# Eight-head softmax attention rewritten in strips of 32 channels, with the scores made twice

### Which function is being tuned?

```python
h = h + L0_ffn(layernorm(h), ...)

def L0_ffn(x, ...):
    q = (x @ Wq + bq).reshape(b, s, H, HD)
    k = (x @ Wk + bk).reshape(b, s, H, HD)
    v = (x @ Wv + bv).reshape(b, s, H, HD)
    scores = einsum('bqhd,bkhd->bhqk', q, k) / sqrt(HD)
    attn = softmax(scores, axis=-1)
    o = einsum('bhqk,bkhd->bqhd', attn, v).reshape(b, s, d) @ Wo + bo
    h = layernorm(x + o) * ln1_g + ln1_b
    ...   # gate by h, one expert for each frame
```

### What was edited?

Heads are taken in strips of 32 channels: a strip holds two heads of 16. Queries and keys are kept twice, once with the odd heads' channels at zero and once with the even heads'. The scores are made first as queries x keys, from 32 channels for each of the four strips into four PSUM banks ("max"), and one VectorE instruction takes the four maxima. These negated maxima are put in an unused channel of each strip, turned by six transposes, and added to the queries ("shift"); the keys have a one in that channel. The scores are then made a second time as keys x queries ("exp"), already less the maximum, two strips at a time into one pair of banks and for 186 (HQ) queries; ScalarE makes the exponentials of two strips and two key tiles in one instruction. What it writes is what the values are multiplied with ("pv"), and a second set of matmuls with a column mask of ones gives the sums. Divisions are by exp of minus the logarithm on ScalarE. The masked queries on GpSimd, the transposes of the probabilities and their copies are gone; the layernorms subtract a mean on VectorE; the biases of the values and of the output are folded into one vector ahead of the stage. The loop over sequences is unrolled. The order of the parts is written out for all engines in one list:

```diff
...
+        def key_tiles(u):
+
+            d = u % 3
+            return ((d, 0), (d, 1)) if d < 2 else ((0, 2), (1, 2))
+
+        def in_tile(j):
+            return min(P, T - j * P)
+
+        def ex_of(u, r0, r1):
+
+            a = (u % 3 * STRIPS + r0) * 2 * HQ
+            return s_buf("ex", u // 3, 2)[:, a:a + (r1 - r0) * 2 * HQ]
+
+        def softmax_parts():
+
+            for n in range(-2, SEQ + 2):
+                yield from there_only(
+                    ("exp", n, 0, 0), ("pv", n - 1, 5, 0), ("turn", n - 2), ("max", n + 1, 1), ("exp", n, 0, 1),
+                    ("pv", n - 1, 5, 1), ("mean", n + 2),
+                    ("exp", n, 1, 0), ("heads", n - 1, 1), ("max", n + 1, 2), ("exp", n, 1, 1), ("pv", n, 0, 0),
+                    ("var", n + 2), ("pv", n, 0, 1),
+                    ("exp", n, 2, 0), ("wo", n - 1), ("pv", n, 1, 0), ("x1", n + 2), ("max", n + 1, 3), ("exp", n, 2, 1),
+                    ("pv", n, 1, 1), ("square", n - 1),
+                    ("exp", n, 3, 0), ("keys", n + 2), ("pv", n, 2, 0), ("max", n + 1, 4), ("exp", n, 3, 1),
+                    ("pv", n, 2, 1), ("queries", n + 2),
+                    ("exp", n, 4, 0), ("heads", n, 0), ("var5", n - 1), ("max", n + 1, 5), ("exp", n, 4, 1),
+                    ("pv", n, 3, 0), ("values", n + 1), ("pv", n, 3, 1),
+                    ("shift", n + 1), ("exp", n, 5, 0), ("norm5", n - 1), ("pv", n, 4, 0), ("exp", n, 5, 1),
+                    ("max", n + 2, 0), ("pv", n, 4, 1))
+                if n == 5:
+                    yield "place", 0
+
+        def there_only(*parts):
+            return [p for p in parts if 0 <= p[1] < SEQ]
...
+            def strip(r):
+                return slice(r * ROW, (r + 1) * ROW)
+
+            def score_groups(what, n, u, h):
+                if what == "max":
+                    qt, par = u // 2, u % 2
+                    if u > 0:
+                        pe.wait_ge(sem("maxes"), n * GROUPS + u)
+                    else:
+                        if n > 0:
+                            pe.wait_ge(sem("shifted"), n)
+                        for name in ("keys_even", "keys_odd", "queries_even", "queries_odd"):
+                            pe.wait_ge(sem(name), n + 1)
+                    q, k, m = of_pair("q", n)[:, par, :], of_pair("k", n)[:, par, :], in_tile(qt)
+                    for r in range(STRIPS):
+                        last = project(ps[r][0:m, 0:T], q[strip(r), qt * P:qt * P + m], k[strip(r), 0:T])
+                    last.then_inc(sem("scores"), 1)
+                else:
+                    done = (n * GROUPS + u) * 2 + h
+                    if (u, h) == (0, 0):
+                        pe.wait_ge(sem("shifted"), n + 1)
+                    if done > 0:
+                        pe.wait_ge(sem("exp"), done)
+                    a = HALVES[u // 3]
+                    for x, (par, j) in enumerate(key_tiles(u)):
+                        q, k, m = of_pair("q", n)[:, par, :], of_pair("k", n)[:, par, :], in_tile(j)
+                        for i in range(2):
+                            r = 2 * h + i
+                            last = project(ps[4 + i][0:m, x * HQ:(x + 1) * HQ], k[strip(r), j * P:j * P + m],
+                                           q[strip(r), a:a + HQ])
+                    last.then_inc(sem("key_scores"), 1)
+
+            def weighted(n, u, x):
+                par, j = key_tiles(u)[x]
+                m = in_tile(j)
+                if x == 0:
+                    pe.wait_ge(sem("exp"), (n * GROUPS + u) * 2 + 2)
                     if u == 0:
+                        pe.wait_ge(sem("values"), n + 1)
+                    if u % 3 == 0 and (n, u) != (0, 0):
+                        pe.wait_ge(sem("head_log"), 2 * n + u // 3)
+                        pe.wait_ge(sem("heads"), 2 * n + u // 3)
+                for r in range(STRIPS):
+                    v = (j * HEADS + 2 * r + par) * ROW
+                    mm(ps[6][strip(r), 0:HQ], vz_of(n)[0:m, v:v + ROW], ex_of(u, r, r + 1)[0:m, x * HQ:(x + 1) * HQ],
+                       start=(u % 3 == 0 and x == 0), stop=(u % 3 == 2 and x == 1), skip_group_check=True)
+                for r in range(STRIPS):
+                    last = mm(ps[6][strip(r), HQ:2 * HQ], K("pair_ones")[0:m, par * ROW:(par + 1) * ROW],
+                              ex_of(u, r, r + 1)[0:m, x * HQ:(x + 1) * HQ], start=False,
+                              stop=(u % 3 == 2 and x == 1), skip_group_check=True)
+                if x == 1:
+                    last.then_inc(sem("pv"), 1)
...
+                elif what == "shift":
+                    pe.wait_ge(sem("maxes"), (n + 1) * GROUPS)
                     for par in range(2):
+                        for qt in range(TILES):
+                            m = in_tile(qt)
+                            last = nc.tensor.transpose(ps[par][:, qt * P:qt * P + m],
+                                                       s_buf("nm", 2 * qt + par, 2 * TILES)[0:m, :],
+                                                       K("ident")[0:m, 0:m])
+                    last.then_inc(sem("max_turned"), 1)
...
+                if what == "exp":
+                    u, h = at
+                    m = in_tile(key_tiles(u)[1][1])
+                    act.wait_ge(sem("key_scores"), (n * GROUPS + u) * 2 + h + 1)
+                    if n > 0:
+                        act.wait_ge(sem("pv"), (n - 1) * GROUPS + u + 1)
+                    go(ex_of(u, 2 * h, 2 * h + 2)[0:m, :].rearrange("p (r c) -> p r c", r=2),
+                       psum[0:m, 4 * 512:6 * 512].rearrange("p (r c) -> p r c", r=2)[:, :, 0:2 * HQ], ACT.Exp,
+                       scale=HD ** -0.5).then_inc(sem("exp"), 1)
...
+                elif what == "heads":
+                    done = 2 * n + at[0]
+                    act.wait_ge(sem("pv"), n * GROUPS + 3 * at[0] + 3)
+                    if done > 0:
+                        act.wait_ge(sem("heads"), done)
+                    go(s_buf("rec"), ps[6][:, HQ:2 * HQ], ACT.Ln).then_inc(sem("head_log"), 1)
+                    act.wait_ge(sem("head_log"), done + 1)
+                    go(s_buf("rec"), s_buf("rec"), ACT.Exp, scale=-1.0).then_inc(sem("head_rec"), 1)
...
+                if what == "max":
+                    u = at[0]
+                    qt, par = u // 2, u % 2
+                    m = in_tile(qt)
+                    dve.wait_ge(sem("scores"), n * GROUPS + u + 1)
+                    if u == 0 and n > 0:
+                        dve.wait_ge(sem("max_turned"), n)
+                    spare = s_buf("nm", u, 2 * TILES)[0:m, :].rearrange("p (r c) -> p r c", c=ROW)
+                    spare = spare[:, :, HD if par == 0 else 0]
+                    nc.vector.tensor_reduce(spare, psum[0:m, 0:4 * 512].rearrange("p (r c) -> p r c", r=4)[:, :, 0:T], AX_X,
+                                            ALU.max, negate=True).then_inc(sem("maxes"), 1)
+                elif what == "shift":
+                    dve.wait_ge(sem("max_turned"), n + 1)
+                    q = of_pair("q", n)[:, :, 0:T]
+                    tt(q, psum[:, 0:2 * 512].rearrange("p (r c) -> p r c", r=2)[:, :, 0:T], q, ALU.add)\
+                        .then_inc(sem("shifted"), 1)
...
-            def unit(n, l, u):
-                if u < UNITS:
-                    dve.wait_ge(sem("scores"), n * UNITS + u + 1)
-                    nc.vector.tensor_reduce(big[:, nm + u % 8:nm + u % 8 + 1], ps[u % 3][:, 0:T], AX_X, ALU.max,
-                                            negate=True).then_inc(sem("nmax"), 1)
-                there, n2, l2, u2 = earlier(n, l, u, 2)
-                if there and u2 % 2 == 0:
-                    dve.wait_ge(sem("prob_turned"), n2 * UNITS + u2 + 1)
-                    if u2 >= 8 or not isinstance(n2, int) or n2 > 0:
-                        dve.wait_ge(sem("pv"), n2 * UNITS + u2 - 7)
-                    nc.vector.tensor_copy(big[:, pt + u2 % 8 * TP:pt + (u2 % 8 + 1) * TP], ps[3 + u2 % 2][:, 0:TP])\
-                        .then_inc(sem("probT0"), 1)
-
...
-            with pool.Fori(0, SEQ // 2) as i:
-                for l in range(2):
-                    pool.wait_ge(sem("queries"), 2 * i + l + 1)
-                    nc.gpsimd.tensor_tensor(s_buf(l, "qm").rearrange("p (h c) -> p h c", c=TP),
-                                            s_buf(l, "q").unsqueeze(1).to_broadcast([P, HEADS, TP]),
-                                            qscale[:, :].unsqueeze(2).to_broadcast([P, HEADS, TP]),
...
```

More of the change, by code:

```diff
@@ L146, in audio_tower @@
     G1, G4 = SEQ // L1, SEQ // L4
[L147 removed]
+    STRIPS = P // ROW
+    HALVES = (0, T - HQ)
+    GROUPS = 6
     BIG = 43136
@@ L222, in audio_tower @@
[L222 to L264, removed]
-            a, b = c2.at[name]
-            return big[:, FREE + l * c2.n + a:FREE + l * c2.n + b]
+        c2 = Columns(FREE)
+        EX = 3 * STRIPS * 2 * HQ
+        for name, w in (("x1", 4 * TP), ("q", 3 * 2 * TP), ("k", 3 * 2 * TP), ("vz", 2 * TILES * HEADS * ROW),
```

(194 more changed lines are left out.)

211 lines of the change are left out of this document (51 added, 160 removed).

### Where does the old version spend its time?

One profiled execution on the slowest core, in us unless ns is written; L12 is line 12 of the kernel. 1 busy time (PEld: TensorE's weight loads), 2 busy tenths in 40 slices (PEclk: granted clock), 3 DMA queues, 4 the chain that ended last, 5 costly groups with the idle time before them and its releaser, 6 DMA issues.

```text
span 1510.5 us, 32681 instructions
## 1 busy us (share of the span) xinstructions
PE 1285.6 (85%) x12240; PEld 828.5 (55%) x12241; DVE 833.8 (55%) x1788; ACT 689.3 (46%) x1440; POOL 295.2 (20%) x310
## 2 busy tenths in 40 slices
PE   5789797689999999699968988888898886999992
PEld 3455464356666666357635555545555554666661
DVE  3786876345555565434455656646665644333335
ACT  3454453356666666334333545444454542333330
POOL 1220202021101114022051212111133414203206
PEclk9899998889999999789968999989999997999995
DMA  6000000120000000012140000000001001112203
GB/s 248 17 1 1 0 1 0 64 118 2 2 0 0 1 1 22 17 54 61 51 188 2 18 6 14 18 17 2 18 6 36 12 12 48 58 42 66 59 28 90
DMA packets 38053, 52.92 MB, mean 35 GB/s; under 512 B 4368, under 2 KB 32016, under 8 KB 36528
## 3 DMA queue, kind: packets, MB, share of 16 engines
q1 hardware_dynamic: 33328, 41.82, 8.2%
q0 software_dynamic: 4608, 9.45, 2.2%
HBM read 33.98 MB, written 17.27 MB: 34 GB/s over the span
## 4 chain that ended last, share of the span: by engine, by line
PE 69%; DVE 15%; ACT 5%; issue 5%; POOL 3%; DMA 1%; SPq 0%; DVEq 0%; POOLq 0%; ACTq 0%
PE ps L654 36%; PE ps L951 6%; PE ps L826 4%; PE ps L941 3%; PE ps L1119 3%; PE ps L842 3%; PE ps L998 2%; POOL big L587 2%; DVE big L1908 2%; PE ps L1116 2%; PE ps L755 1%; DVE big L1929 1%; DVE big L1926 1%; PE ps L752 1%; PE ps L738 1%
## 5 line engine op out<-in xcount | busy, mean ns | idle before, releaser
L654 PE MATMUL ps<-big 16*64 16x64 f32 (+4 forms) x3840 | 377.5, 295 | 20.7 <-DVE big L1699 6.5
L654 PE MATMUL ps<-big,cst 128*128 128x376 f32 (+3 forms) x416 | 169.4, 531 | 60.0 <-ACT big L1168 20.2
L654 PEld LDWEIGHTS ps<-big 16*64 16x64 f32 (+2 forms) x3840 | 163.2, 145 | 96.0 <-issue 83.1
L1238 ACT ACTIVATE big<-ps,big 128x371 f32<-128x371 f32 x192 | 109.5, 572 | 106.1 <-DVE big L1528 106.1
L1528 DVE TENSOR_REDUCE big<-ps 128x1 f32<-128x371 f32 x192 | 104.2, 543 | 68.5 <-PE ps L654 67.7
L654 PEld LDWEIGHTS ps<-big,cst 128*128 128x128 f32 x416 | 76.7, 208 | 119.1 <-issue 36.4
L587 POOL DMA_INDIRECT big<-slot_y,slot_no x72 | 68.2, 947 | 256.9 <-DMA slot_y<-big 236.1
L654 PE MATMUL ps<-big,lay 128*128 128x376 f32 x256 | 102.5, 538 | 12.4 <-DVE big L1929 7.4
L1908 DVE TENSOR_TENSOR big<-ps,cst 128x768 f32<-128x768 f32 x64 | 58.3, 954 | 98.3 <-PE ps L654 98.3
L951 PE MATMUL ps<-big 128*128 x832 | 110.5, 276 | 2.3 <-DVE big L1718 1.0
L826 PEld LDWEIGHTS ps<-cst,big 128*128 128x128 f32 x576 | 74.2, 143 | 63.5 <-issue 31.6
(11 more groups left out here) (215 smaller groups left out, 2245.0 us busy)
## 6 DMA issues: line engine op xcount, KB each, us to landing
big<-slot_x SPq DMA_DIRECT2D x26, 256.0 KB
slot_y<-big SPq DMA_DIRECT2D x26, 256.0 KB, 2.3
lay<-in_lay SPq DMA_DIRECT2D x8, 581.0 KB, 3.6
slot_x<-h_all SPq DMA_DIRECT2D x4, 1024.0 KB, 13.3
big<-in_w SPq DMA_DIRECT2D x2, 2048.0 KB, 10.5
big<-in_xcol SPq DMA_DIRECT2D x8, 289.8 KB
big<-in_b SPq DMA_DIRECT2D x1, 2048.0 KB, 17.1
big<-in_wa SPq DMA_DIRECT2D x1, 2048.0 KB, 7.3
```

The costliest lines, as they stand in the source:

```text
L654: return mm(out, w, x, start=True, stop=True)
L1238: go(big[:, pa + u % 4 * TP:pa + u % 4 * TP + T], ps[u % 3][:, 0:T], ACT.Exp, bias=big[:, nm + u % 8:nm + u % 8 + 1], accum_out=s_buf(l, " ...
```

### How fast was the old version?

| | before |
|---|---|
| time, median of 3 runs | 1508.18 us |
| time of the profiled execution, and its span | 1512.31 us, 1510.5 us |
| TensorE matmul busy | 1285.6 us (85%) |
| TensorE weight load busy | 828.5 us (55%) |
| VectorE busy | 833.8 us (55%) |
| ScalarE busy | 689.3 us (46%) |
| GpSimd busy | 295.2 us (20%) |
| granted TensorE clock, mean | 0.923 |

### What happened to the run time?

Faster: a run takes 2.6% less time than it did.

The changed kernel took 1470.03 us (median of 4 runs, 1466.74 to 1475.56) against 1509.43 us for the kernel before (median of 4). The ratio is 0.9744, 95% interval 0.9708 to 0.978. The time lies inside the forecast range, 7 us above the forecast.

A forecast was written before the change was run, and what follows sets the result against it. TensorE was taken to bound the softmax stage. 57 us saved over eight sequences, less some 12 us given back at the first, made net about 45 us off 1509.43: 1463 us predicted, range 1430 to 1508.

The forecast's parts named there:

- The new attention does with strips side by side what took 27.7 us: Softmax stage, TensorE: four 32-channel strips overlap, so attention takes 20.6 us a sequence, 7.1 less, 57 us over eight.
- the strongest way to a slower kernel that was named: Softmax stage: strips of 128 output columns do not overlap; 12 us more per sequence, about 1610 us; slower had chance 0.12.
- A group of turned scores: Second scores on TensorE: twelve groups a sequence, each two rounds of 186 columns, 12 x 0.63 = 7.6 us.
- projections and stalls: Rest of each sequence in the softmax stage beside the old attention's 27.7 us: about 11 us.
- ScalarE's and VectorE's new instructions are hidden: Softmax stage: exponentials at most 1.14 us, four maxima at most 2.16; twelve rounds, 21 us, hidden under TensorE's other work.
- The first sequence must make all its maxima before any exponential: Stage start: six maxima of 2.8 us, 17 us, against 4.87 us waiting for masked queries; some 12 us given back.

### Why was the prediction right, and where its sizes were off?

The main cause of the measured gain is that TensorE, which sets the pace of the softmax stage before and after, has less to do for each sequence: at a granted clock of 1.00 a sequence takes 32.46 us instead of 38.30, and TensorE's busy time in it falls from 36.57 to 30.86 us. The stretch that holds the eight sequences' score and value work is 61 us shorter. Of that the start of the stage gives back 24 us. No run undid one part of the change alone, such as the unrolled loop, so what each part gave is worked out from the lengths of instructions.

The forecast had three steps.

*The new attention does with strips side by side what took 27.7 us, 7.1 us less a sequence, 57 us in all.* The mechanism was right, and 7.2 us a sequence were measured in the middle of the stage (39.73 to 32.49 us); that the numbers agree so well is partly luck. At the same clock the gain was 5.8 us a sequence, 47 us in eight. The other 1.4 us come from the old kernel, where the clock dropped in four of the six middle sequences and two were longer than the rest; the sum did not have this. The changed kernel had no drop there (clock 1.00 over 129.95 us); whether the change is what kept it up was not tested.

The overlap that the step rests on was tested. Four more matmuls of 32 channels in every maximum group (the first scores: one matmul for each of four strips, whose maxima VectorE takes together) cost 1.83 us a group when all took the same strip and wrote one bank (1595.73 us in all), and 0.52 us when each took its own strip and bank (1501.38 us): a factor of 3.5. If strips had not run side by side, the strongest way to a slower kernel that was named, the six maximum groups alone would have cost 6 x (1.83 - 0.52) = 7.9 us more a sequence. The Trainium skill's page "TensorEngine Tiling (Array Packing)" gives, under Theoretical Speedup, up to 4x where a dimension is at most 32; the factor measured here agrees.

The old stage was bound by TensorE, though not wholly. With every transpose of the probabilities made twice, a sequence of the kernel before took 44.80 us instead of 38.30 at the same clock, 6.5 us more, where the transposes added 7.9 us of work (1555.21 us in all). So work on TensorE counted there for about four fifths of its length, and the forecast counted it in full.

Inside the step two errors cancelled. A group of turned scores (the second scores, keys x queries, four matmuls of 186 columns) takes 0.82 us, not 0.63, and the six turns of the maxima, 0.8 us, were left out: by its parts the new attention takes 6 x 0.65 + 12 x 0.82 + 12 x 0.77 + 0.8 = 23.8 us a sequence, not 20.6. That is 3.9 us less than the old one, not 7.1. What is left for projections and stalls, which the forecast took as unchanged, fell at the same clock from 38.3 - 27.7 = 10.6 us to 32.5 - 23.8 = 8.7 us; where this came from was not taken apart. With the matmuls of a turned group made twice, the second pass took 0.63 us, so the 0.63 was right for groups in a row, and the 0.2 us is paid once, by a group with value matmuls in column strips or full matmuls around it. The Trainium skill's page "TensorEngine Tiling (Array Packing)" says under Key Properties that "Changing tiling mode (not just tile) drains the TensorE"; the 0.2 us agrees with it, though no run here changed the mode alone.

*ScalarE's and VectorE's new instructions are hidden.* Right. In four middle sequences of 129.95 us TensorE was busy for 123.41; an exponential of 744 columns took 0.80 us (bounded at 1.14) and the maxima of four strips 1.72 us (bounded at 2.16). Extra TensorE work came out in the time nearly in full (0.54 us a group of the 0.63 us that a second pass of turned scores takes), as it would not if the other two set the pace.

*The first sequence must make all its maxima before any exponential, 12 us given back.* The mechanism was right, the term was half of what it should be: 24 us. The stage's first matmul came 3.2 us later, behind the folding of the biases and other preparations, which the sum did not have; from there to the first turned scores it took 35.7 us where the old stage had taken 14.7 to its first unit. Six maximum steps, each a group's matmuls and then VectorE's maximum, took 3.45 us each, not 2.8, since the granted clock was 0.52 there and a group's matmuls took 1.66 us; the turn of the maxima and the shift of the queries, 2 us, were left out; and the projections, made one after another with a hand-off at each, took 13 us where the old ones without their wait for GpSimd had taken 10. With matmuls put in the gaps to keep TensorE busy the clock was at full, a maximum step took 2.73 us, close to the 2.8 of the forecast, and the stretch took 28.5 us. So 7 us of the 21 are the low clock of the new start, and the rest is the chain through VectorE and the hand-offs. (The old start had a low clock too, 0.62 over its 14.7 us.)

A last 3.7 us came from the end of the stage, which the forecast did not count. In all 57 - 12 = 45 us were forecast, and 61 - 24 + 4 = 41 us came by the spans, 39 us by the medians. The time came so near because the 12 us that the start cost beyond its term were in part made up by terms that the sum did not have: the end of the stage, and the old kernel's slower clock.

### What carries over to other kernels?

Where heads are narrow, cut the contraction to strips of 32 channels into different banks and check on the timeline that a group of four costs about what one matmul did; here that paid for making the scores a second time and still saved 5.8 us a sequence at the same clock. Price a rewritten loop in two parts, the steady pace by the engine that is busy there, and the start by its chain of hand-offs, at the clock that the rows show for that stretch. A work item made twice on an engine tells what it costs on the path: here 0.52 us for four strips, 1.83 us for one, and four fifths of the length of the old transposes. Read such costs, and the gain itself, from stretches with the same granted clock: the mean over all sequences gave 7.2 us where the work gave 5.8.

### What did the runs show of the hardware that was not expected?

The granted clock moved between its two levels (1.2 and 2.4 GHz) where TensorE was busy for most of the time. In the changed kernel it was 0.52 over a start in which TensorE was busy for 25.69 of 36.89 us, in matmuls of about 1.6 us with gaps of 0.3 to 1.8 us. With 22 more matmuls in the gaps that start had a clock of 1.00; yet later in the same execution, right behind an idle gap of 0.89 us in the last sequence, it fell to 0.50 and stayed there from 555 to about 620 us. From 560 to 600 us TensorE was busy for 35.01 of 40 us. On its timeline:

```profile
555.07 1.61 PE L656 MATMUL ps<-big 32*128 32x186 f32 x8 [0.89 <-ACT big L1278]
...
560.77 1.60 PE L656 MATMUL ps<-big,smx 128*128 128x371 f32 x2
```

The changed kernel had the same gap at the same place. There the clock fell too, but by 564 us it was back at full, as the same matmuls at either level show:

```profile
559.77 0.97 PE L656 MATMUL ps<-big 32*128 32x186 f32 x8 [0.89 <-ACT big L1269]
...
561.45 0.88 PE L856 MATMUL ps<-big,cst 128*32 128x186 f32 x8
...
564.49 0.89 PE L656 MATMUL ps<-big,smx 128*128 128x371 f32 x2
...
565.65 0.50 PE L856 MATMUL ps<-big,cst 128*32 128x186 f32 x8
```

The kernel before waits with TensorE for ScalarE once in a sequence, for 1.73 to 2.16 us. Behind four of six such waits in the middle of its stage the clock fell to 0.50 for a few microseconds; behind the other two it did not, though both took 1.73 us, as one of the four did. It did not fall in the middle sequences of the changed kernel, where no wait was longer than 0.8 us, but neither did it with the transposes made twice, where the waits were 1.18 us and TensorE once stood idle for 3.70 us. So the length of one gap does not tell whether the clock falls.

The four executions of the kernel with the extra matmuls differ by 19 us, and the longer ones have the lower mean clock; what decides when the clock falls and comes back was not tried.
